# Norm, experts and the next norm in one stage by blocks of tokens, with the second attention's keys and values in it

**Trace summary.** How to read it: one execution, slowest core, us unless ns; L and a number is a source line. 1 busy time by engine, 2 the same in 40 slices (tenths; PEclk the granted TensorE clock), 3 DMA queues, 4 the chain that set the end, 5 groups by cost and what they waited for, 6 DMA issues and landing times. The chain is left out here.

```text
span 3511.0 us, 56665 instructions
## 1 busy us (share of the span) xinstructions
PE 3116.8 (89%) x23380; PEld 1187.8 (34%) x23380; DVE 2454.7 (70%) x2971; ACT 1738.7 (50%) x1811; POOL 2095.5 (60%) x985
## 2 busy tenths in 40 slices
PE   3599999999999999999999999995863799999947
PEld 1233433333333333343343333332541233333224
DVE  5567677777677667767777767754564687888748
ACT  3144444444444444444444444452430587877833
POOL 0087898788888888789788888896110221211022
PEclk7799999999999999999999999997875799999969
DMA  1000000000000000000000000001000100000000
GB/s 57 0 6 1 1 7 1 1 7 1 1 1 7 1 1 7 1 1 7 1 1 3 1 1 1 1 1 45 1 20 13 54 9 17 9 11 8 2 1 25
DMA packets 29296, 29.19 MB, mean 8 GB/s; under 512 B 9517, under 2 KB 26606, under 8 KB 29038
## 3 DMA queue, kind: packets, MB, share of 16 engines
q1 hardware_dynamic: 29038, 25.57, 2.4%
HBM read 17.68 MB, written 2.10 MB: 6 GB/s over the span
## 5 line engine op out<-in xcount | busy, mean ns | idle before, releaser
L410 POOL TENSOR_TENSOR a_acc_p<-a_acc_p,a_prob 128x1024 f32<-128x1024 f32 x704 | 1718.1, 2440 | 355.4 <-ACT a_prob L468 283.6
L468 ACT ACTIVATE a_prob<-slot,a_mask_bias 128x1024 f32<-128x1024 f32 x928 | 989.8, 1111 | 926.1 <-PE slot L685 925.3
L502 DVE TENSOR_REDUCE a_part_max<-wide 128x2 f32<-128x1024 f32 x896 | 1091.3, 1218 | 493.4 <-PE wide L666 485.2
L700 PE MATMUL bank<-a_prob,a_val 128*64 128x512 f32 x3712 | 895.5, 604 | 0.2 <-ACT a_prob L468 0.2
L1075 ACT ACTIVATE a_prob<-slot,a_mask_bias 128x1024 f32<-128x1024 f32 x416 | 455.4, 1116 | 80.9 <-PE slot L1261 70.4
L666 PE MATMUL wide<-a_k_hi,a_q_hi 64*128 64x512 f16 (+1 forms) x2048 | 359.6, 363 | 63.2 <-DVE a_part_max L502 58.3
L1125 DVE TENSOR_REDUCE a_part_max<-wide 128x1 f32<-128x512 f32 x514 | 334.5, 683 | 90.7 <-PE wide L1249 54.5
L700 PEld LDWEIGHTS bank<-a_prob,a_val 128*64 128x64 f32 x3712 | 226.4, 136 | 434.9 <-issue 320.9
L685 PE MATMUL slot<-a_q_hi,a_k_hi 64*128 64x512 f16 x1856 | 353.1, 377 | 9.0 <-DVE a_k_lo L493 4.8
L685 PE MATMUL slot<-a_q_lo,a_k_hi 64*128 64x512 f16 x1856 | 352.6, 377 | 0.0
L685 PE MATMUL slot<-a_q_hi,a_k_lo 64*128 64x512 f16 x1856 | 352.4, 376 | 0.0
(11 more groups left out here) (295 smaller groups left out, 3271.5 us busy)
## 6 DMA issues: line engine op xcount, KB each, us to landing
a_w_staged<-in_w SPq DMA_DIRECT2D x8, 384.0 KB, 3.1
x_res<-in_x SPq DMA_DIRECT2D x1, 2048.0 KB, 8.7
a_q_op<-a_hi SPq DMA_DIRECT2D x128, 16.0 KB, 1.8
out_x<-x_res SPq DMA_DIRECT2D x16, 128.0 KB, 1.7
nx_context<-in_ctxt SPq DMA_DIRECT2D x1, 1601.0 KB, 6.5
a_w_staged<-in_w1a SPq DMA_DIRECT2D x4, 385.0 KB, 3.1
ctx_rows<-in_ctx SPq DMA_DIRECT2D x1, 1536.0 KB
a_k_op<-a_hi SPq DMA_DIRECT2D x96, 16.0 KB, 1.8
```

The source lines that it names most:

```text
L410: nc.gpsimd.tensor_tensor(acc, before, prob[:, k % R, :], ALU.add).then_inc(added_p, 1)
L468: nc.scalar.activation(prob[:, k % R, :], slot[:, :], ACT.Exp, bias=mbias[:, t:t + 1]).then_inc(probs_ready, 1)
L502: nc.vector.reduce_max(part_max[:, w % 2, :, j, c], pairs, AX.X).then_inc(max_used, 1)
L700: ins = nc.tensor.matmul(av[r, :], val[g % 2][:, t, r], prob[:, k % R, h * QB:(h + 1) * QB], start=(t == 0), stop=(t == NT - 1), tile_posi ...
```

**Starting point.**

| what | value |
|---|---|
| timed, median of 3 (lowest to highest) | 3516.6 us (3516.3 to 3516.61) |
| profiled execution, its own time | 3512.97 us |
| its span in the trace | 3511.0 us |
| mean granted TensorE clock | 0.943 of full speed |
| busy: TensorE, VectorE, GpSimd, ScalarE | 89%, 70%, 60%, 50% |
| first attention's last write of `x` | 2434 us |
| second norm of tokens begins, last low half written | 2435, 2465 us |
| first and last `moe_y` product of the experts' loop | 2491, 2589 us |
| norm ahead of the second attention: first statistics, last low half | 2594, 2617 us |
| `stage_cross`: first GpSimd operation, first scores | 2618, 2739 us |

**Task.**

```python
x = x + tanh(g_xattn[0]) * perceiver_attention(context, layernorm(x), mask, ...)
# experts: 8 of them with a hidden width of 128, the two best of each token
n = layernorm(x)
p = softmax(n @ router_w + router_b); w = top_2_of(p), scaled to sum 1, else 0
x = x + tanh(g_ffn[0]) * sum_e(w[:, e] * (gelu(n @ W1[e] + b1[e]) @ W2[e] + b2[e]))
# second attention: 16 heads of 16; q from x, k and v from the context
n = layernorm(x)
q, k, v = n @ Wq.T + bq, context @ Wk.T + bk, context @ Wv.T + bv
x = x + tanh(g_xattn[1]) * (softmax(q k.T / 4) v @ Wo.T + bo)
x = x + tanh(g_ffn[1]) * bitlinear_ffn(layernorm(x), ...)
```

**Change tried.** One stage, `stage_middle`, takes the place of the norm, the experts and the norm after them. It makes the first norm by blocks of four token tiles, splits the context and the weights of the second attention there, projects the keys and values of all four groups (32 jobs, numbered by group, keys first), lays the keys into their rows with one DMA over all 1664 columns per part of a head, runs the experts' loop, and makes the next norm by blocks, the statistics of a block inside the loop. Four of the jobs stand ahead of the routing on TensorE, the rest around it, all ahead of the loop. The value bias comes in as a matmul of two rows. `stage_cross` gets keys, values and split weights in `keep`; it projects only queries, two blocks ahead and then one per unit.

```diff
--- before.py
+++ after.py
-def stage_norm(nc, m, tag, src, nt, hi=None, lo=None, norms=1, affine=None, rows=None, ahead_of_use=(), context=None):
+def stage_norm(nc, m, tag, src, nt, hi=None, lo=None, norms=1, affine=None, rows=None, ahead_of_use=()):
...
-        self.jobs = [("k", 0), ("k", 1), ("k", 2), ("k", 3), ("q", 0), ("v", 0), ("v", 1), ("v", 2), ("v", 3), ("q", 1), ("q", 2), ("q", 3)]
-        self.nj, self.early = len(self.jobs), 5
-        self.job_at = (2, 11, 16)
+        self.job_at, self.ahead = 2, 2
...
-def stage_cross(nc, m, w_in, wo_in, mask_in, bv_in, bo_in, ahead_of_use):
...
+def stage_cross(nc, m, keep, wo_in, mask_in, bo_in, ahead_of_use):
...
-                if i == 0:
-                    for r in ([laid_k(g, c) for c in range(NU)] if u == 0 else []) + [laid_q(g, u)]:
-                        pe.wait_ge(laid[r % a.stage], LAID * (r // a.stage + 1))
...
                     z, jc = divmod(i, a.blocks * a.full)
+                    if jc == 0:
+                        pe.wait_ge(laid[w % a.stage][z], LAID * (w // a.stage + 1))
...
-            for p in early_jobs:
+            for p in range(a.ahead):
                 project(p)
-            pe.wait_ge(prep, 1)
             for n in range(a.lead):
                 task(n)
                 if n == a.tasks + 1:
                     turn(0)
-                if n % 4 == 3 and a.early + n // 4 < a.nj:
-                    project(a.early + n // 4)
+            pe.wait_ge(prep, 1)
             for w in range(a.units):
                 for s in range(S):
                     n = w * S + s + a.lead
...
+def keep_for_cross(nc, ctx):
+    a = Middle()
...
+    keep.k_op = [[sb(f"k_op{g}{z}", [P, CTXP], FP16) for z in range(a.pairs)] for g in range(a.groups)]
+    keep.val = [sb(f"val{g}", [P, NCT, P]) for g in range(a.groups)]
+    keep.w_hi = sb("w_hi", [P, a.groups, 3 * DC * P], FP16)
+    keep.w_lo = sb("w_lo", [P, a.groups, 3 * DC * P], FP16)
+    keep.qk_bias = sb("qk_bias", [P, a.groups, 2])
+    return keep
...
+def stage_middle(nc, m, gate, weights, fetch, context, w_in, bv_in, keep):
...
+            for g in range(a.groups):
+                sp.wait_ge(k_split, NC * (g + 1))
+                sp.wait_ge(k_ones, a.pairs * (g + 1))
+                for i in range(a.heads):
+                    r, r0 = slice(i * a.pitch, i * a.pitch + a.head), i % 2 * HALF
+                    for b, part in enumerate((k_hi, k_hi, k_lo)):
+                        rows = slice(r0 + b * a.head, r0 + (b + 1) * a.head)
+                        sp.dma_start(keep.k_op[g][i // 2][rows, :], part[r, g % 2, :]).then_inc(laid[g % 2], 16)
...
+            w_split(0)
+            c_split(0)
+            e_split(0)
+            c_split(1)
+            c_split(2)
+            c_split(3)
+            e_split(1)
+            w_split(1)
+            for p in range(0, NC):
+                k_low(p)
+            e_split(2)
+            e_split(3)
+            ones_of(0)
+            w_split(2)
+            w_split(3)
+            for g in range(1, a.groups):
+                for p in k_jobs[NC * g:NC * (g + 1)]:
+                    k_low(p)
+                ones_of(g)
...
+            act.wait_ge(eps_set, 1)
+            deviation(0, 0)
+            w_high(0)
+            deviation(0, 1)
+            c_high(0)
+            x_high(0, 0)
+            deviation(0, 2)
+            c_high(1)
+            x_high(0, 1)
+            e_high(0)
...
+            evacuate(2)
+            evacuate(3)
+            evacuate(4)
+            e_high(2)
+            evacuate(5)
+            e_high(3)
+            evacuate(6)
             act.wait_ge(shifted, 1)
             nc.scalar.activation(flat(lg), flat(lg), ACT.Exp).then_inc(exp_done, 1)
+            evacuate(7)
...
             for g in range(NB):
-                act.wait_ge(wt_turned, g + 1)
-                nc.scalar.activation(wt_h[:, g * QB:(g + 1) * QB], sbank(g), ACT.Copy).then_inc(wt_read, 1)
+                weights_high(g)
+                evacuate(14 + g)
+            for p in range(14 + NB, a.nj):
+                evacuate(p)
...
+            nc.vector.memset(eps[:, :], EPS).then_inc(eps_set, 1)
+            stat(0, 0)
+            stat(0, 1)
+            scale(0, 0)
+            stat(0, 2)
+            scale(0, 1)
+            x_low(0, 0)
...
                 if b and e == 1:
                     residual(b - 1)
+                if b and e == a.stats_at:
+                    stat(1, b - 1)
+            scale(1, 0)
+            scale(1, 1)
             residual(NB - 1)
+            stat(1, NB - 1)
+            x_low(1, 0)
+            scale(1, 2)
...
+            def project(p):
+                g, kind, c = a.jobs[p]
+                at, w = a.chunks[c]
+                if p >= 4:
+                    pe.wait_ge(evacuated, p - 3)
+                pe.wait_ge(w_lo, g + 1)
+                pe.wait_ge(c_lo, c + 1)
...
+                if kind == "k":
+                    for q, (wt_, x) in enumerate(passes):
+                        for d in range(DC):
+                            col = (DC + d) * P
+                            ins = nc.tensor.matmul(out[:, 0:w], wt_[:, g, col:col + P], x[:, d, at:at + w],
+                                                   start=(q == 0 and d == 0), stop=(q == 2 and d == DC - 1))
...
+            turn(0, 0)
+            turn(0, 1)
+            project(0)
+            turn(0, 2)
+            project(1)
+            turn(0, 3)
+            project(2)
+            project(3)
+            for b in range(NB):
+                route(b)
+            for p in range(4, 12):
+                project(p)
             first(0)
             first(1)
+            project(12)
+            project(13)
             pe.wait_ge(weights_done, 1)
             for g in range(NB):
                 if g >= 2:
                     pe.wait_ge(wt_ready, g - 1)
                 for j in range(4):
-                    ins = nc.tensor.transpose(sbank(g)[:, j * P:(j + 1) * P], wt[:, 4 * g + j, :], m.ident[:, :])
+                    ins = nc.tensor.transpose(sbank(g)[0:NE, j * P:(j + 1) * P], wt[:, 4 * g + j, :], m.ident[:, :])
                 ins.then_inc(wt_turned, 1)
+                project(14 + g)
+            for p in range(14 + NB, a.nj):
+                project(p)
             pe.wait_ge(wt_ready, NB)
+            pe.wait_ge(picked, NE)
+            pe.wait_ge(evacuated, a.nj)
...
+            for b in range(NB):
+                turn(1, b)
...
+            keep = keep_for_cross(nc, ctx)
...
-                stage_norm(nc, m, "nx1", m.x, NX, m.xh, m.xl, ahead_of_use=fetch, context=t["ctxt"])
-                stage_experts(nc, m, 2, experts)
+                stage_middle(nc, m, 2, experts, fetch, t["ctxt"], t["w1a"], t["bv"], keep)
...
-            stage_norm(nc, m, "nx2", m.x, NX, m.xh, m.xl)
...
-            stage_cross(nc, m, t["w1a"], t["wo1"], (t["all_row"], t["all_cols"]), t["bv"], t["bo"], fetch)
+            stage_cross(nc, m, keep, t["wo1"], (t["all_row"], t["all_cols"]), t["bo"], fetch)
```

More of the change, by code:

```diff
@@ L148, in stage_norm @@
         block = ctx.enter_context(nc.Block())
[L150 to L165, removed]
+        fetched = sem("fetched")
         @block.sync
         def _(sp):
-            if context is not None:
-                sp.dma_start(c32[:, :, 0:CTX], context.rearrange("(c p) t -> p c t", p=P)).then_inc(c_loaded, 16)
             for dst, source in ahead_of_use:
@@ L844, in stage_cross @@
         block = ctx.enter_context(nc.Block())
-        early_jobs = range(a.early)
-        filling_jobs = range(a.early, a.nj)
         def job_of(w, s):
[L850 to L874, removed]
+            return w + a.ahead if s == a.job_at and w + a.ahead < a.units else None
+        order = [("proj", p) for p in range(a.ahead)]
         uses = []
@@ L910, in lay @@
             def lay(p):
[L911 to L916, removed]
-                else:
[L918 to L927, removed]
+                if p:
+                    sp.wait_ge(late_lo, p)
+                else:
+                    sp.wait_ge(early_lo, 1)
+                if p >= NU:
+                    sp.wait_ge(scores_ready, (p - NU + 1) * S)
+                n, u = p % a.stage, p % NU
                 for h in range(G):
-                    to = (k_op[g] if kind == "k" else q_op[g % 2])[h // 2]
+                    if p == 0 and h % 2 == 0:
+                        sp.wait_ge(q_zeroed, h // 2 + 1)
                     r, r0 = slice(h * a.pitch, h * a.pitch + a.head), h % 2 * HALF
-                    for b, part in enumerate((hi, hi, lo) if kind == "k" else (hi, lo, hi)):
+                    for b, part in enumerate((hi, lo, hi)):
                         rows = slice(r0 + b * a.head, r0 + (b + 1) * a.head)
-                        sp.dma_start(to[rows, at], part[r, n, 0:w]).then_inc(laid[n], 16)
+                        sp.dma_start(q_op[h // 2][rows, u * QB:(u + 1) * QB], part[r, n, :]).then_inc(laid[n][h // 2], 16)
             def lay_shift(w):
```

(185 more changed lines are left out.)

319 lines of the change are left out of this document (165 added, 154 removed).

**Forecast.** Chains of waits bound the kernel from the first attention's end to the second's first score, then its loop is near TensorE's limit; -64 - 18 - 15 + 30 = -67 us gives 3450 us, 8 times in 10 between 3422 and 3482.

**After the run.** The edit saved 2.2% of the run time.

The changed kernel takes 3437.53 us (median of 4 runs, 3433.15 to 3439.3) against 3516.45 us before: a ratio of 0.9776, 95% interval 0.976 to 0.9793. The span of the profiled execution fell from 3511.0 to 3431.4 us, by 79.6 us.

| stretch | before | after | difference | predicted |
|---|---|---|---|---|
| last write of `x` by the first attention to the first expert product | 56.5 | 86.9 | +30.4 | +30 |
| experts' loop, first product to last low half | 99.8 | 107.3 | +7.5 | none |
| on to the last low half of the second norm | 26.7 | 15.8 | -10.9 | -15 |
| on to the second attention's first scores | 121.4 | 54.4 | -67.0 | -64 |
| its loop, on to the next norm's statistics | 634.8 | 594.4 | -40.4 | -18 |

What follows compares the result with a forecast made beforehand.

Steps and rivals of the forecast that it cites:

- The start of the second attention: From 2618 us to the first score, 121 us before: three waits go, one query block and the maximum tasks stay; 64 us saved.
- The loop of the second attention: Second attention's loop: a unit of 56 operations falls from about 39.6 to 37.7 us; of 23 us, 18 counted as queries stay.
- The start of the experts' loop: Ahead of the experts' loop: 32 projections join, 66 us at half clock, partly filling idle time; loop starts about 30 us later.
- The second norm by blocks: Norm after the experts, its statistics inside the experts' loop: saves about 15 of 26 us.
- The slower rival: TensorE at half clock waits for splits, experts start 100 us later, second attention's loop gives nothing: about 3538 us; slower 0.03.

**Why the prediction was right on the total and wrong in its terms.**

The prediction was 3450 us, between 3422 and 3482, and the kernel took 3437.53. It was right that the kernel gets faster, but of its four terms two were close, two were off, and one effect was not foreseen. That the total came so close is in part luck: the second attention's loop gave 22 us more than counted, and the second norm (4 us less) and the experts' loop (7.5 us, not foreseen) took some 12 of them back.

**The main cause.** The keys and values of the context left the second attention's stage. With the stages merged but the keys and values left where they were, the kernel took 3504.57 us against 3517.15: some 13 us of the gain. The other 66 us or so come with the move, net of its price ahead of the experts. Between the traces of that kernel and of the changed one, the start of the second attention falls by 66 us and its loop by 42, and the experts begin 40 us later.

**The start of the second attention: -64 predicted, -67 measured.** The prediction took three waits off this stretch (for split weights, laid rows and the shift) and left one block of queries and the maximum tasks, about 13 and 43 us; they take 10.8 and 43.5. The size was right, and so was the mechanism. Before, one DMA queue issued 48 key layings ahead of the first of the queries, and TensorE waited 38.05 us for these; then the tasks, at two 685 ns reductions each, took the rest. After, one query block goes ahead (5.05 us of wait). With 48 key layings alone put back ahead of the queries, their issue took 30.85 us, TensorE waited 32.33 us, and the first scores came 27.5 us later. The other 40 us (split weights, projections between the tasks, the wait for the first shift) are read from the trace and were not put back one by one.

**The loop of the second attention: -18 predicted, -40.4 measured.** This is the step that failed. The prediction took VectorE's 119 operations in 80 us, in a stretch of the kernel before without projections, as the rate of a loop free of them, so that a unit of 56 operations fell only from 39.6 to 37.7 us. That stretch itself held a wait of 2.56 us for the shift and a clock of 0.96. Freed, the loop makes 122 to 124 operations in 80 us, 36.1 to 36.7 us a unit, and by the trace its units take 36.8: over 12 units that is 34 to 42 us less than at 39.6, which fits the 40.4 measured. The prediction counted projections as work and left out the queue: layings stood ahead of the shift, and TensorE waited behind them six times, 14.1 us in all, three times behind keys (8.3 us) and three times behind queries (5.9 us). The change took the keys out and lays the queries one block a unit, and none of the six is left.

The work of 24 such projections, put back alone, made the loop 17.6 us longer; key layings alone 33.4 us; both 50.4 us. Each cause is thus shown to lengthen the loop. The shares are read from the unit lengths. A unit with projections, but with neither such a wait nor a fallen clock, took 38.2 us before against 36.8: an estimate of 17 us for the work of 12 units, beside the 17.6 measured. The waits are 14.1 us. At or just behind three of them the granted clock fell to half (1.2 GHz), and the units that began so took 1.4 to 2.5 us longer than their likes, 6 us in all. Some 3 us stay open. The queue's share was not measured by a run of its own, as the spare layings overshot and the queries' new order was not tried alone; nor was the work put back that GpSimd did in the loop before on keys, values and weights.

**The start of the experts' loop: +30 predicted, +30.4 measured.** The prediction priced the 32 projections at 66 us at half clock and half that at full clock, and let idle time take some of it. The sum was right, its make-up only in part. With no projections in the merged stage the loop began 9 us earlier than before, so the projections cost about 40 us there, and the norm by blocks gives 9 back. TensorE did reach 2.4 GHz partway, as forecast: the granted clock was 0.62 of it from 2435 to 2465 us, 0.80 to 2490 and 1.00 to 2520.

**The experts' loop itself: nothing predicted, +7.5 measured.** The change cut the routing weights and their picking matrix from 128 rows to 8. With these and the 2-row value bias at 128 rows again, the loop took 100.1 us (99.8 before the change) and the kernel 3418.24 us. Some 6 of the 7.5 us are 0.20 us in each step of the loop. Most of the rest lies in the first step, where the granted clock fell to half for a short while; in the padded kernel it did not. This price is in the merged stage, not in the projections: without them the loop took 108.2 us too.

**The second norm by blocks: -15 predicted, -10.9 measured.** The mechanism was right and the size too large. After the last expert product the last block still passes scaling, transposes and halves: 15.8 us are left, where 11 to 12 had been assumed; TensorE waits 4.61 us of that for one scaled block at 2638.05.

**The slower rival, 3538 us:** TensorE stuck at half clock and a loop that gives nothing back, as VectorE binds it. The clock rose, and the loop gave back more than was counted. VectorE alone did not bind it: with the projections' work put back, and none of it on VectorE, VectorE made 116 operations in 80 us where it had made 124.

**What to carry to other kernels.**

Price a transfer by its place in the queue, not by its bytes: look in the queue's own timeline at what stands ahead of the one that TensorE will wait for. Before a stretch is taken as the rate of a loop without some work, check it for the waits of that same work, and count the whole loop. Cutting an operand's rows to those in use can cost TensorE time where matmuls of few rows alternate with full ones.

**What the runs showed of the hardware.**

**Matmuls of few rows between full ones.** In the experts' loop a full matmul started 0.30 us after one of 8 rows, and 0.21 us after one of 128 rows holding the same data and zeros. The first matmul of 8 rows came later too, 0.52 us behind the start of the full pair ahead of it (2549.55 to 2550.07), where the kernel before has 0.43. Between the two matmuls of 8 rows it was 0.23 us. So each change of height cost 0.09 us, and a step took 3.24 us against 3.04. A block of the value projection (a 2-row bias matmul and six of 128 rows) began every 0.60 us, with a 128-row bias every 0.39. The matmuls of 8 rows do not take longer themselves (0.37 to 0.38 us at either height), and nor do their weight loads, as the groups by form of the experts' loop show (busy, mean ns), after and before:

```profile
L1710 PEld LDWEIGHTS slot<-mid_wt_lo,mid_pick 8*128 8x128 f16 x30 | 2.8, 93 | 0.0
```

```profile
L1529 PEld LDWEIGHTS slot<-moe_wt_lo,moe_pick 128*128 128x128 f16 x30 | 2.9, 98 | 3.5
```

The Trainium skill ("TensorE: Matmul & The Clock Gate", section "LDWEIGHTS (loading the stationary operand)") says that a load of 32 rows takes as long as one of 128. The trace agrees, with 93 ns for 8 rows beside 98: the loss lies at the change from one height to the other, and what in the engine makes it stays open.

**A small transfer's place in the queue.** A key laying of up to 16 KB took about 0.64 us of SyncE's queue (30.85 us for 48). One of 52 KB took no more, as the changed kernel's timeline of SyncE shows:

```profile
2485.16 1.24 SPq L1335 DMA_DIRECT2D a_k_op<-mid_k_hi  x2
2486.44 0.60 SPq L1335 DMA_DIRECT2D a_k_op<-mid_k_lo  x1
```

The change lays the keys over the whole context at once, 48 transfers where the kernel before makes 192. The Trainium skill ("DMA: Bandwidth & Descriptors", section "Rules for kernel authors") advises joining many small transfers, as under 64 KB one pays mostly overhead; these rows agree.

**The clock after a wait.** In the second attention's loop of the kernel before, the granted clock was at half (1.2 GHz) at the ends of the waits of 4.17 and 2.56 us, and the first matmul took 0.61 us; after waits of 1.64 to 2.18 us it took 0.39. The first matmul does not tell all: 1.2 us behind the end of the 2.18 us wait the clock fell as well (0.51 from 2945.8 to 2949.3 us). Nor does the wait's length alone: in the kernel with the stages merged but the keys and values left in place, the clock fell at or just behind waits of 1.64, 1.66 and 1.89 us (0.51, 0.50 and 0.50), and stayed at 1.00 behind one of 2.25 us.
